# Eight-core fused block: the second mixture's first units beside the recall's last chunks, other PSUM banks, warming products in three places

**Trace summary.** The page is one execution under the profiler, slowest core; times in us unless marked ns, Lnnn a source line. Parts: engine busy times, 40 slices in busy tenths (PEclk is TensorE's granted clock), DMA queues, the critical chain, the costliest instruction groups (busy, mean ns, idle before and its releaser), DMA issues. The chain is left out here.

```text
span 324.7 us, 6925 instructions; the slowest of 8 cores (321.5 to 324.7 us)
## 1 busy us (share of the span) xinstructions
PE 278.0 (86%) x2597; PEld 134.3 (41%) x2597; DVE 206.3 (64%) x589; ACT 175.2 (54%) x349; POOL 60.5 (19%) x161
## 2 busy tenths in 40 slices
PE   8998759998999989969999979767988576999994
PEld 4454222233323323414643434334776352634452
DVE  1135979999689588713567758678655678424343
ACT  2124457987799499788466656422312112466550
POOL 3211020510400101011081264231210233110100
PEclk9699996999799799999999999997999965589999
DMA  6800460000000000000000000000000000000000
GB/s 181 289 8 0 145 189 2 2 2 2 2 2 2 0 3 2 2 0 2 3 0 1 2 1 0 0 2 1 2 2 2 1 3 0 0 1 2 13 14 9
DMA packets 5718, 7.26 MB, mean 22 GB/s; under 512 B 4090, under 2 KB 4540, under 8 KB 5428
## 3 DMA queue, kind: packets, MB, share of 16 engines
q1 hardware_dynamic: 5414, 6.71, 6.9%
q10 hardware_dynamic: 270, 0.11, 0.1%
HBM read 6.54 MB, written 0.27 MB: 21 GB/s over the span
## 5 line engine op out<-in xcount | busy, mean ns | idle before, releaser
L881 ACT ACTIVATE b_prob<-bank 128x512 f32<-128x512 f32 (+1 forms) x152 | 80.9, 585 | 17.5 <-PE bank L779 16.6
L895 DVE TENSOR_REDUCE b_m<-bank 128x2 f32<-128x1024 f32 x64 | 74.5, 1219 | 7.6 <-PE bank L730 7.5
L1289 ACT ACTIVATE m_hidden<-bank 128x768 f32<-128x768 f32 (+1 forms) x48 | 35.1, 756 | 22.8 <-PE bank L1193 22.2
L794 PE MATMUL bank<-b_prob,v_all 128*9 128x256 f32 x512 | 41.5, 399 | 0.0
L779 PE MATMUL bank<-q_st,k_st 64*128 64x512 bf16 (+1 forms) x216 | 31.4, 328 | 5.3 <-ACT b_prob L881 4.4
L730 PE MATMUL bank<-k_st,q_st 64*128 64x512 bf16 x128 | 25.9, 409 | 3.1 <-DVE b_m L895 2.1
L1282 ACT COPY m_gate_rows<-bank 128x384 f32<-128x384 f32 (+1 forms) x36 | 16.3, 452 | 17.8 <-PE bank L1180 17.8
L1193 PE MATMUL bank<-m_xd,n_w 64*128 64x384 f32 (+1 forms) x96 | 23.5, 581 | 1.7 <-DVE k_answer L1928 1.7
L1207 PE MATMUL bank<-m_hidden,d_w 128*64 128x384 f32 (+1 forms) x96 | 17.7, 475 | 3.4 <-DVE m_term L1407 3.4
L671 POOL CAST b_top_part<-b_top 128x8 bf16<-128x8 f32 (+1 forms) x9 | 1.8, 201 | 97.4 <-DVE b_top L925 95.9
L1193 PE MATMUL bank<-m_xd,d_w 64*128 64x384 f32 (+1 forms) x96 | 19.5, 490 | 0.0
(11 more groups left out here) (305 smaller groups left out, 448.8 us busy)
## 6 DMA issues: line engine op xcount, KB each, us to landing
xt<-in_x SPq DMA_DIRECT2D x2, 1088.0 KB, 10.1
d_w<-in_L_ffn_rows SPq DMA_DIRECT2D x1, 520.0 KB, 12.1
d_last<-in_L_ffn_last SPq DMA_DIRECT2D x1, 520.0 KB, 14.1
n_w<-in_L_ffn_rows SPq DMA_DIRECT2D x1, 516.0 KB, 4.1
n_last<-in_L_ffn_last SPq DMA_DIRECT2D x1, 516.0 KB, 5.0
d_w<-in_L_ffn_w SPq DMA_DIRECT2D x1, 512.0 KB, 5.9
n_w<-in_L_ffn_w SPq DMA_DIRECT2D x1, 512.0 KB, 5.9
w_raw<-in_L_tok_W SPq DMA_DIRECT2D x1, 288.0 KB
```

The source lines that it names most:

```text
L794: last = nc.tensor.matmul(p_o[r:r + DH + 1, cols], v_all[:, y, 2 * j + e, :], prob[:, slot(e, y), cols], start=(t == 0 and half == 0), sto ...
L881: nc.scalar.activation(prob[:, U % RING, 0:w], p_s[:, U % S_RING, 0:w], ACT.Exp, scale=float(D) ** -0.5).then_inc(exp_done, 1)
L895: nc.vector.tensor_reduce(m3[:, pair, i // 2, i % 2], out, axis=AX.X, op=ALU.max).then_inc(freed_dve, 1)
L1289: nc.scalar.activation(hidden[:, n % HR, :, 0:width(k)], p_z[:, n % ZR, :, 0:width(k)], ACT.Relu).then_inc(relu_done, 1)
```

**Old kernel.**

| what | value |
|---|---|
| time, median of three runs | 326.96 us |
| the profiled execution: its own time, its span | 326.55 us, 324.7 us |
| spans of the eight cores | 321.5 to 324.7 us |
| TensorE busy | 278.0 us (86%) |
| VectorE, ScalarE, GpSimd busy | 206.3, 175.2, 60.5 us |
| recall's tile loop in TensorE's program | from about 228 us |
| units 0, 1, 2 of the second mixture begin on TensorE | 269.5, 272.8, 276.9 us |
| mean granted TensorE clock of this core | 0.925 |
| granted clock 220 to 230 us, 260 to 270 us | 0.83, 0.62 |

**Reference program.**

```python
h = tokens(x, W)                      # windowed DFT and projection: 1024 tokens of 64
h = concatenate([h, txt])             # 1056 rows
h = h + attention(layernorm(h))       # 8 heads
h = h + ffn0(layernorm(h))            # mixture of 16 experts, top 2, hidden 128, and a norm of its own
h = h + recall(layernorm(h))          # recurrent state with decay 0.97, normed at each step
h = h + ffn1(layernorm(h))            # mixture of 8 experts, top 2, hidden 256

# recall, one step
x_t = normalise_l1(0.97 * x_state + relu(v_prev @ Dx.T))
a   = rho . x_t
y_t = relu(_ln(a) @ Dy.T) * relu(x_t)
v   = _ln(y_t @ E.T)
rho = 0.97 * rho + outer(_ln(v_prev), x_t)

# a mixture, computed densely and weighed by the gates
out = sum_e combine[..., e] * (relu(x @ W1[e].T + b1[e]) @ W2[e].T + b2[e])
```

**Modification.** Second mixture: its first-layer sums move to banks 6-7 and 4-5, its second-layer sums to banks 2 and 1, its small products to banks 3 and 0. Units 0 and 1 are issued inside the recall's program, ahead of the third answer; the turn and logits of chunk 1 move from places 2 and 4 to 7 and 8, the gates of chunks 0 and 1 from 3 and 7 to 4 and 11. In the recall, VectorE measures and enters chunks 1 and 2 earlier, the first gates of the second mixture are made ahead of the second answer's entry, and TensorE turns chunk 1 in the tile loop and chunk 2 ahead of the second answer, while the first answer moves behind the loop. Warming products are products whose result is not read; they now stand in three places: 8 in the first mixture's tail, the 14 ahead of the scan (in bank 3 instead of 5), and 18 in the recall's tail. ScalarE copies the first chunk's sum (`keep_sum(0)`) ahead of the scaling of chunk 1's values.

```diff
-    WARM_SCAN, LATE_SPREAD = 14, BEHIND if feed else None
-    TURN_AT, LOGITS_AT, GATES_AT = ((-1, 6, 10), (-1, 7, 12), (4, 11, 17)) if feed else ((-1, 2, 10), (-1, 4, 12), (3, 7, 15))
+    WARM_SCAN, WARM_END, LATE_SPREAD = 14, 2, BEHIND
+    TURN_AT, LOGITS_AT, GATES_AT = ((-1, 6, 10), (-1, 7, 12), (4, 11, 17)) if feed else ((-1, 7, 10), (-1, 8, 12), (4, 11, 15))
...
-    p_z, p_y = bank[:, 0:4, :].rearrange("p (s q) n -> p s q n", s=2), bank[:, 4:6, :]
-    p_c, p_w, p_w_bf = bank[:, 6, :], bank[:, 7, :], bank[:, 7, :].bitcast(BF16)
+    z_banks, y_banks, at_c, at_w = ((0, 2), (4, 5), 6, 7) if feed else ((6, 4), (2, 1), 3, 0)
...
-            recall["gpsimd"](pool, lambda: norm_root(g, norm, pool, 0))
+            recall["gpsimd"](pool, lambda: norm_root(g, norm, pool, 0), lambda: split_gates(0))
...
             elif what == GATES:
+                if k == 0 and not feed:
+                    pe.wait_ge(recall["answers_read"], 2)
...
-            if n < 2 and not feed:
-                pe.wait_ge(recall["answers_read"], NCH - 1 + n)
+            if n == 1 and not feed:
+                pe.wait_ge(looked, 1)
...
+            if j == 1 and not feed:
+                pe.wait_ge(recall["answers_read"], NCH)
...
-                nc.tensor.matmul(bank[:, 5, :], g.warm[:, 0:P], g.warm[:, :], start=True, stop=True)
+                nc.tensor.matmul(bank[:, 3, :], g.warm[:, 0:P], g.warm[:, :], start=True, stop=True)
...
-            recall["tensor"](pe, lambda: misc(0, TURN), lambda: misc(0, LOGITS))
+            recall["tensor"](pe, lambda: misc(0, TURN), lambda: misc(0, LOGITS), first_layer)
...
-                if i < UNITS_ALL:
+                if (0 if feed else 2) <= i < UNITS_ALL:
                     first_layer(i)
...
+                if feed and n >= UNITS_ALL:
+                    keep_warm(WARM_END)
                 second_layer(n - BEHIND)
+                if feed and n >= UNITS_ALL:
+                    keep_warm(WARM_END)
                 second_layer(n + 1 - BEHIND)
...
             recall["scale_values"](act, 0)
             recall["relu"](act, 1)
-            recall["scale_values"](act, 1)
...
-    p_idle, WARM_LEVELS, WARM_SCAN = bank[:, 5, 2 * P:4 * P], 4, 7
+    p_idle, WARM_LEVELS, WARM_SCAN, WARM_TAIL = bank[:, 5, 2 * P:4 * P], 4, 7, 12
...
-    p_l = [bank[:, 1, :], bank[:, 0, :], bank[:, 7, :]]
+    p_l = [bank[:, 1, :], bank[:, 0, :], bank[:, 1, :]]
...
+            if k == 2:
+                pe.wait_ge(v_read, 1)
...
-        later = {5: (turn_la, 0), 6: (core, 0), 7: (answer, 0)}
+        later = {5: (turn_la, 0), 6: (core, 0), 7: (turn_la, 1)}
...
-        turn_la(1)
+        answer(0)
         core(1)
+        keep_warm(WARM_TAIL)
+        turn_la(2)
+        keep_warm(WARM_TAIL // 2)
         answer(1)
-        turn_la(2)
         turn()
         core(2)
         logits()
+        unit(0)
+        unit(1)
         answer(2)
...
         keep_sum(0)
+        scale_values(act, 1)
         keep_x(0)
...
-        later = {5: 0}
+        later = {5: 0, 7: 1}
...
+        measure_recalled(1)
+        mask(7)
+        enter_recalled(1)
         gate(0)
-        mask(7)
-        measure_recalled(1)
+        mask(8)
+        measure_recalled(2)
         measure_answer(0)
-        mask(8)
-        enter_recalled(1)
+        enter_recalled(2)
         enter_answer(0)
-        measure_recalled(2)
         dve.wait_ge(joined, 1)
-        measure()
+        measure(0)
         gate(1)
-        enter_recalled(2)
-        enter()
+        enter(0)
         measure_answer(1)
         gate(2)
+        choose(0)
+        gate_of(0)
         enter_answer(1)
-        choose()
         measure_answer(2)
+        dve.wait_ge(joined, 2)
+        measure(1)
         enter_answer(2)
```

More of the change, by code:

```diff
@@ L1043, in mixture_programs @@
     is1, is2, gate, gate_rest, gate_part = (own[n] for n in ("is1", "is2", "gate", "gate_rest", "gate_part"))
-    p_z, p_y = bank[:, 0:4, :].rearrange("p (s q) n -> p s q n", s=2), bank[:, 4:6, :]
-    p_c, p_w, p_w_bf = bank[:, 6, :], bank[:, 7, :], bank[:, 7, :].bitcast(BF16)
+    z_banks, y_banks, at_c, at_w = ((0, 2), (4, 5), 6, 7) if feed else ((6, 4), (2, 1), 3, 0)
+    p_z, p_y = lambda n: bank[:, z_banks[n % ZR]:z_banks[n % ZR] + 2, :], lambda j: bank[:, y_banks[j % YR], :]
+    p_c, p_w, p_w_bf = bank[:, at_c, :], bank[:, at_w, :], bank[:, at_w, :].bitcast(BF16)
     p_turn = lambda k: p_w if k else bank[:, 3 if feed else 5, :]
-    p_logit = lambda k: p_w if k else bank[:, 6, :]
+    p_logit = lambda k: p_w if k else bank[:, 6 if feed else 4, :]
     cols_of = lambda k: slice(first_col(k), first_col(k) + width(k))
@@ L1116, in gpsimd @@
         else:
-            recall["gpsimd"](pool, lambda: norm_root(g, norm, pool, 0))
+            recall["gpsimd"](pool, lambda: norm_root(g, norm, pool, 0), lambda: split_gates(0))
             for k in range(1, NCH):
                 norm_root(g, norm, pool, k)
-            for k in range(NCH):
+            for k in range(1, NCH):
                 split_gates(k)
@@ L1192, in first_layer @@
                 r = slice(q * D, q * D + D)
-                last = nc.tensor.matmul(p_z[:, n % ZR, q, 0:width(k)], ex["w1"][r, lo:lo + P], xd[r, cols_of(k)], start=True, stop=True)
+                last = nc.tensor.matmul(p_z(n)[:, q, 0:width(k)], ex["w1"][r, lo:lo + P], xd[r, cols_of(k)], start=True, stop=True)
             last.then_inc(hidden_done, 1)
@@ L1205, in second_layer @@
                 pe.wait_ge(attention["joined"], 2 + 2 * j)
+            if j == 1 and not feed:
+                pe.wait_ge(recall["answers_read"], NCH)
             for q in range(2):
-                last = nc.tensor.matmul(p_y[q * D:q * D + D, j % YR, 0:width(k)], ex["w2"][:, 2 * pr + q, f, :], hidden[:, n % HR, q, 0:width(k)],
+                last = nc.tensor.matmul(p_y(j)[q * D:q * D + D, 0:width(k)], ex["w2"][:, 2 * pr + q, f, :], hidden[:, n % HR, q, 0:width(k)],
                                         start=(f == 0), stop=(f == HALVES - 1), skip_group_check=True)
@@ L1288, in relu @@
                 act.wait_ge(summed, n - HR + 1)
-            nc.scalar.activation(hidden[:, n % HR, :, 0:width(k)], p_z[:, n % ZR, :, 0:width(k)], ACT.Relu).then_inc(relu_done, 1)
+            nc.scalar.activation(hidden[:, n % HR, :, 0:width(k)], p_z(n)[:, :, 0:width(k)], ACT.Relu).then_inc(relu_done, 1)
         def keep_late(n):
@@ L1305, in scalar @@
             recall["scalar"](act, lambda: untangle(0))
-            soften(0)
         for n in range(UNITS_ALL + BEHIND):
@@ L1322, in scalar @@
                 attention["keep_out"](act, 1)
+            if n == 0:
                 soften(0)
+            if feed and n == 0:
                 attention["keep_out"](act, 2)
@@ L1406, in weigh @@
             out = acc[:, k % 2, cols] if pr == 0 else term[:, j % 2, cols]
-            nc.vector.scalar_tensor_tensor(out, p_y[:, j % YR, cols], ex["b2"][:, pr:pr + 1], gate_rows[:, j % CR, cols], ALU.add, ALU.mult).then_inc(weighed, 1)
+            nc.vector.scalar_tensor_tensor(out, p_y(j)[:, cols], ex["b2"][:, pr:pr + 1], gate_rows[:, j % CR, cols], ALU.add, ALU.mult).then_inc(weighed, 1)
         def join(j):
@@ L1481, in vector @@
         else:
-            recall["vector"](dve, lambda: measure(0), lambda: enter(0), lambda: choose(0))
-            measure(1)
+            recall["vector"](dve, measure, enter, choose, gate_of)
             measure(2)
         enter(1)
-        if not feed:
-            gate_of(0)
         for n in range(UNITS_ALL + BEHIND):
@@ L1694, in grow, with gpsimd @@
         nc.gpsimd.tensor_tensor(grow_rs[:, ts], v_root[:, ts], g.grow[:, ts], ALU.mult).then_inc(grown, 1)
-    def gpsimd(pool, root):
+    def gpsimd(pool, root, split):
         for k, (lo, hi) in enumerate(CHUNKS):
@@ L1700, in gpsimd, with tensor @@
             nc.gpsimd.tensor_tensor(a_rs[:, 0, lo:hi], a_rs[:, 1, lo:hi], g.minus_half[:, lo:hi], ALU.pow).then_inc(a_rstd, 1)
-            if k == 1:
-                norm_root(g, rnorm, pool, 0)
+        norm_root(g, rnorm, pool, 0)
         root()
-        for k in range(1, NCH):
-            norm_root(g, rnorm, pool, k)
-    def tensor(pe, turn, logits):
+        norm_root(g, rnorm, pool, 1)
+        split()
+        norm_root(g, rnorm, pool, 2)
+    def tensor(pe, turn, logits, unit):
         def score(t):
@@ L1862, in scalar, with vector @@
                 keep_la(later[t])
-        keep_la(1)
         keep_la(2)
         untangle()
-    def vector(dve, measure, enter, choose):
+    def vector(dve, measure, enter, choose, gate_of):
         def mask(t):
```

**After the run.** The edit saved 3.6% of the run time.

The ratio of the time after to the time before is 0.9636 (95% interval 0.9578 to 0.9694): 315.1 us against 326.96, 11.9 us less. The median over all four runs after, 322.11 us, also holds two runs in which some cores ran at a lower clock, so the comparison uses the undisturbed ones. The profiled execution took 315.46 us. Slowest core: 313.6 us now, 324.7 before.

What follows compares the result with a forecast made beforehand. The prediction took TensorE's queue to bound the end, through the half clock and two waits. Its terms, 3.3 + 5 + 2 + 0.7 - 0.5 = 10.5 us, gave 316.5 us, range 312 to 322.

Steps and rivals of the forecast that it cites:

- Two waits come off, 3.3 us: Second mixture, TensorE: unit 1's 1.69 us wait for the third answer and chunk 1's turn's 1.63 us wait vanish: 3.3 us.
- Units 0 and 1 get banks of their own and run ahead of the third answer: Second mixture's start: own banks let both units run before the third answer, removing unit 1's 1.69 us wait.
- The 18 warming products in the recall's tail hold the clock, 5 us: Recall's tail: they fill idle time after which the clock fell; half-clock work from 276.1 to about 286.2 us shrinks about 5 us.
- VectorE's earlier reads, 2 us, an estimate: Recall: its own last products and VectorE's earlier reads of chunks 1 and 2 together give 2 us, an estimate.
- The first sum's copy gives 0.7 us, the first mixture's eight products cost up to 0.5: Copying the first sum ahead of the values gains about 0.7 us; eight products in the first mixture's tail cost at most 0.5.
- If the clock falls but the waits vanish, about 321: Second mixture and recall's tail: TensorE's clock still falls but both waits go, giving about 321 us; no separate chance given.
- The mixture holds up the third answer, 330 us: Recall's end: clock falls anyway, 26 warming products cost up to 4 us, mixture delays third answer: 330 us; slower overall 0.05.

**Why the total came close to the forecast and the steps behind it did not.**

**Main cause.** TensorE works through its program in order, and the turn of the second mixture's chunk 1 (the products that transpose the chunk's normalised rows) can't run until VectorE has made those rows. The change puts the turn behind unit 6 instead of ahead of unit 2, so units 2 to 6 fill the time until then. With the turn, logits and gates of chunk 1 alone put back into the changed kernel, the ratio to the kernel before went from 0.9636 to 0.9941: 0.0305 of 326.96 us, 10.0 of the 11.9 us. In that run TensorE idled 6.50 us ahead of the turn while VectorE was busy for most of that time, the granted clock fell to 0.50 meanwhile, and the next two units took 2.93 us, against 1.56 us at full clock. The three were moved together; their later waits in that run are short, 0.9 us at the logits and 0.7 us at the gates. In the changed kernel the longest wait there, on a core that kept its clock, is 0.8 us:

```profile
PE bank L1785 <- DVE k_yT L1918: 0.8, 1, 0.8
PE bank L1768 <- DVE k_answer L1940: 0.8, 1, 0.8
PE bank L1167 <- POOL n_gate_part L1090: 0.3, 1, 0.3
PE bank L1147 <- DVE n_xn L1359: 0.3, 1, 0.3
```

(TensorE's waits from 257 to 290 us on core 4 of the kernel after: waited for, us in total, times, longest.)

The Trainium skill, "TensorE: Matmul & The Clock Gate", section "Step-by-step: what each phase is for", says that matmuls stay in program order and that only weight loads are pulled ahead. The trace agrees: with the turn put back, unit 2's products stayed behind it for 6.50 us, though the ReLUs that empty their banks had ended by 269.3 us, just as the wait began.

**In the old order the late place only meets the next wait.** The kernel before with only the late places was slower, at a ratio of 1.0064. Its VectorE makes the gates of chunk 0 behind the rows of chunk 1, so TensorE waited 2.77 us for those gates where it had waited 1.63 us for the turn. The change also moves those gates ahead of the second answer's entry, and there the wait for them is 0.3 us or none. That the gates' move is what lets the late place pay is argued from these waits and not shown: the gates' move was not run by itself.

**The forecast.** It gave 316.5 us with a range of 312 to 322. The ratio gives 315.1 us; the median of all four executions, 322.11, lies just above the range. That 316.5 and 315.1 are so close is luck in good part, since terms were wrong both ways. The parts taken back one at a time don't add up to the gain either: what one part is worth depends on the others.

- *Two waits come off, 3.3 us.* Mis-sized; this was the step that failed worst. It added the idle gaps of 1.69 us (for the third answer) and 1.63 us (for the turn) in the old trace. But the old gap is not what the place decides in the new kernel. Before, TensorE reached the turn 46.0 us after the recall's first score on the slowest core, and the rows were ready 1.63 us later. With the turn put back into the changed kernel it got there after 38.3 us, since its other work comes earlier, and the rows after 44.8: a wait of 6.50 us. With the clock lost in that wait, the place decides over 10.0 us. The forecast treated it as a wait removed, where it is work moved into VectorE's time.
- *Units 0 and 1 get banks of their own and run ahead of the third answer.* Right in size as far as the noise lets one see: with those two units alone put back behind the answer the ratio was 0.9697, so they are worth about 2.0 us, against the 1.69 us wait, and the two intervals overlap.
- *The 18 warming products in the recall's tail hold the clock, 5 us.* Wrong in cause and size. Without them the changed kernel ran at 0.9711, so they carry about 2.5 us, with overlapping intervals. Added to the kernel before they gave 1.0007. On the slowest core the clock fell in spite of them, to a mean of 0.66 from 260 to 270 us. It comes back where TensorE has no long wait left: even without the products TensorE was busy all of 270 to 280 us on the slowest core and the clock was at 0.93, where in the kernel before it was busy 6.68 of these 10 us, at 0.50.
- *VectorE's earlier reads, 2 us, an estimate.* Not shown. Counted from the recall's first score the turn of chunk 1 comes 3 us earlier on five cores and 0.6 us on the slowest. By themselves the reads bring nothing: with the two units and the turn, logits and gates of chunk 1 put back and these reads kept, the kernel took 327.6 and 328.8 us.
- *The first sum's copy gives 0.7 us, the first mixture's eight products cost up to 0.5.* From the output product of the first mixture's chunk 1 to the recall's first score the slowest core took 25.88 us before and 25.84 after, so its time shows nothing of either. Over the eight cores the median of this stretch fell from 28.1 to 25.8 us, and three cores that kept their clock all through it took 24.3 us. No run takes these parts apart.
- *If the clock falls but the waits vanish, about 321.* That case was run, the changed kernel without the tail's products: 317.5 us. The clock lost there costs less than the forecast said, since it comes back sooner.
- *The mixture holds up the third answer, 330 us.* It doesn't end that way: putting the two units behind that answer cost about 2.0 us instead of gaining.

**What to carry to other kernels.**

When an engine with a fixed order waits for a result that a busy engine makes, look at what stands behind the wait and is ready: moving that work ahead can be worth more than the gap that the old trace shows (1.63 us here), namely the idle time that the rest of the change would open there (6.50 us) and the clock lost in it. Check which wait comes next, since the move alone can meet another result made too late by the same engine, as the gates were here. In this kernel warming products helped, by about 2.5 us, only once no long wait followed them; ahead of a wait of 3.18 us they brought nothing.

**What the hardware showed that was not expected.**

- Cores with the same program part ways on the clock. In one execution of the changed kernel five cores kept a granted clock of 1.00 from 260 to 270 us, while on two it fell to 0.50 near 262 us and was back before 270; those two took 81.7 us from the recall's first score to the last output product, the five 79.3 to 79.4. The two were also the slowest of that execution, with spans of 313.5 and 313.6 us; the next took 312.2.
- The clock falls inside a wait, not only after it. With the turn, logits and gates of chunk 1 put back, TensorE ran its last product before the wait until 269.25 us at full clock; the granted clock was 0.78 over 272 to 274 and 0.50 over 274 to 276, and the first units behind the wait ran at it. The Trainium skill, "TensorE: Matmul & The Clock Gate", section "HAM oscillation — how this bites in real kernels", describes waits for transfers between bursts of matmuls after which work begins at the lower clock, and advises for such a kernel to restructure the loop so that TensorE stays at the higher one. The trace agrees for a wait on VectorE: behind the 6.50 us two units took 2.93 us; in the changed kernel, where they run ahead of the turn, the same two took 1.56.
